# Expert table read once a tile, another order of gating and routing around the last shared batch

### Which function is being tuned?

```python
# x, f: (4, 512, 512); cond: (4, 128); everything float32
y  = bi_wkv(x, f, f, L0_cond_w, L0_cond_u, cond)    # forward and reverse scan along T, quotient num / den,
                                                    # times sigmoid(x) * (0.8 + 0.2 * tf)
# layer 0: eight experts, one for each token, and a shared expert
logits = y @ router_w                               # (2048, 8)
e, score = argmax(logits), sigmoid(max(logits))
moe    = (silu(ys @ gate_w[e]) * (ys @ up_w[e])) @ down_w[e]      # ys = y * score
shared = (silu(y @ s_gate) * (y @ s_up)) @ s_down
x = x + moe + shared
# layer 1: the same quotient with L1_cond_w and L1_cond_u and with the new x under the sigmoid, then
x = x + bitlinear(gelu(bitlinear(y1, w1)), w2)      # ternary weights, 8-bit activations, d_ff = 2048
```

### What does the change do?

In the first part, batches 1 and 2 (`middle(k)`) gate one row group a step: VectorE no longer does groups 2 and 3 of a batch in one step, the inversion of a batch's first two steps stands ahead of `gate_t`, and in the last step both `gate_t` and `hidden` stand ahead of the inversion. The logits of the last batch move from the head of row group 12 to between the down products of batch 2: after tiles 8 and 9; their rows are turned inside tile 10's down product, and the counts inside tile 11's. VectorE runs `route_2` ahead of `gate_t(12)`. ScalarE copies two down banks between the first two `xe_load`, and those of tiles 14 and 15 ahead of loads 2 and 3. `rows_turned(0)` and `(1)` come before the inversion of their step. In the second part TensorE reads a slot's two table entries once, one slot or more ahead, where it read them before each of the three products. In the third part the third `gelu` of a tile moves ahead of the first rescaling of the tile before, and the largest value is taken over three quarters and one quarter of a row instead of two halves.

```diff
+        def middle(k):
+            return 4 <= k < NT - 4
         def gated_in(z):
             k = z - FIRST
-            if not 0 <= k < NT or k % 4 == 3:
+            if not 0 <= k < NT or k % 4 == 3 or middle(k):
                 return []
...
@@ scalar, first part
                     act.wait_ge(s_stat, NU)
                     xe_load(0)
-                    xe_load(1)
                     down_copy(NT - 4)
                     down_copy(NT - 3)
-                if 4 <= k < NT and c == 0:
+                    xe_load(1)
+                if k == NT - 4:
+                    logit_copy(k // 4)
                     down_copy(k - 2)
-                if c in (1, 2) and 0 <= k < NT:
+                if 0 <= k < NT and (c in (1, 2) or c == 3 and middle(k)):
                     gate_tanh(k)
+                if c == 3 and middle(k):
+                    ytok_copy(k)
...
                 if 4 <= k < NT - 4 and c == 0:
+                    down_copy(k - 2)
                     down_copy(k - 1)
...
                 if z == NCH + FIRST:
+                    down_copy(NT - 2)
+                    down_copy(NT - 1)
                     xe_load(2)
                     xe_load(3)
-                    down_copy(NT - 2)
-                    down_copy(NT - 1)
...
@@ scalar, second and third part
+                if n is not None and n + 1 < 2 * NCH:
+                    source(n + 1)
                 if s + 4 < NS:
                     xe_load(s + 4)
-                if n is not None and n + 1 < 2 * NCH:
-                    source(n + 1)
...
+                if t < NT:
+                    gelu(t, 2)
                 if t >= 1:
                     scale_2(t - 1, 0)
                 if t + 2 < NT:
                     scaled_1(t + 2)
-                if t < NT:
-                    gelu(t, 2)
...
@@ tensor
-            def down(*tiles):
+            def down(*tiles, amid=None):
...
+                if amid:
+                    amid()
                 j = KF - 1
...
+            def counts():
+                pe.wait_ge(s_wsum, 1)
+                mm(MPS[:, 384:386], ones[:], wsum[:], start=True, stop=True)
+                pe.wait_ge(s_oh, 1)
+                mm(MPS[:, 128:256], upper, rt[:, 5, :], start=True, stop=True)
+                mm(MPS[:, 256:384], ones[:], rt[:, 5, :], start=True, stop=True).then_inc(s_cum, 1)
...
-                if k == NT - 4:
-                    down(k - 1)
-                    logit_rows(b)
...
                     else:
-                        down(4 * b + 2)
+                        pe.wait_ge(s_yq, 4 * B)
+                        logits(B - 1)
+                        down(4 * b + 2, amid=lambda: logit_rows(B - 1))
+                        down(4 * b + 3, amid=counts)
...
-            def e_weights(s):
-                return pe.value_load(tabi[0:1, 1, s:s + 1], min_val=0, max_val=WE)
-
-            def e_loaded(s, m):
-                pe.wait_ge(s_wl[m], pe.value_load(tabi[0:1, 0, s:s + 1], min_val=16, max_val=16 * E))
+            entry = {}
+            def e_entry(s):
+                entry[s] = (pe.value_load(tabi[0:1, 1, s:s + 1], min_val=0, max_val=WE),
+                            pe.value_load(tabi[0:1, 0, s:s + 1], min_val=16, max_val=16 * E))
 
             def e_gate(s):
-                at = e_weights(s)
-                e_loaded(s, 0)
+                at, loaded = entry[s]
+                pe.wait_ge(s_wl[0], loaded)
...
             pe.wait_ge(s_tab, 1)
+            e_entry(0)
+            e_entry(1)
...
                 if s + 1 < NS:
                     e_up(s + 1)
+                if s + 2 < NS:
+                    e_entry(s + 2)
                 e_down(s)
...
@@ vector
+                if middle(k):
+                    if k % 4 == 0:
+                        invert(n)
+                        logits(k // 4)
+                        gate_t(k)
+                    elif k % 4 == 1:
+                        hidden(k - 1)
+                        invert(n)
+                        gate_t(k)
+                        hidden(k)
+                    elif k % 4 == 2:
+                        gate_t(k)
+                        invert(n)
+                        hidden(k)
+                    else:
+                        gate_t(k)
+                        hidden(k)
+                        invert(n)
+                    quotient(n)
+                    continue
...
                     route_in()
+                    route_2(dve, st, v_)
                 if ks:
                     gate_t(ks[0])
-                if k == NT - 4:
-                    route_2(dve, st, v_)
+                if k == NT - 1:
+                    rows_turned(0)
+                    rows_turned(1)
                 if n is not None:
                     invert(n)
...
             def largest(t, h):
-                dve.wait_ge(s_gelu, 4 * t + 2 * h + 2)
-                st.mark(v_.tensor_reduce(S(a, 8 + h), gel[:, a, h * 1024:(h + 1) * 1024], AX.X, ALU.max,
+                dve.wait_ge(s_gelu, 4 * t + 3 + h)
+                st.mark(v_.tensor_reduce(S(a, 8 + h), gel[:, a, 3 * h * 512:(3 + h) * 512], AX.X, ALU.max,
```

More of the change, by code:

```diff
@@ L837, in _ @@
                 if 0 <= k < NT and c == 0:
-                    logit_copy(k // 4)
-                    if k == NT - 4:
+                    if k < NT - 4:
+                        logit_copy(k // 4)
+                    else:
                         down_copy(k - 1)
@@ L847, in _ @@
                     ytok_copy(t)
-                if 0 <= k < NT - 4 and c == 2:
+                if 0 <= k < 4 and c == 2:
                     gate_tanh(k + 1)
@@ L1020, in _ @@
                 yb = y0T[:, b % 2]
-                if c == 0:
+                if c == 0 and b < B - 1:
                     pe.wait_ge(s_yq, 4 * (b + 1))
@@ L1038, in _ @@
                     logit_rows(b)
[L1039 to L1044, removed]
                 tiles = ytok_tiles(k)
@@ L1083, in e_up @@
             def e_up(s):
-                at = e_weights(s)
-                e_loaded(s, 1)
+                at, loaded = entry[s]
+                pe.wait_ge(s_wl[1], loaded)
                 pe.wait_ge(s_h, NT + s)
@@ L1094, in e_down @@
             def e_down(s):
-                at = e_weights(s)
-                e_loaded(s, 2)
+                at, loaded = entry[s]
+                pe.wait_ge(s_wl[2], loaded)
                 pe.wait_ge(s_ehT, s + 1)
@@ L1341, in _ @@
                     hidden(ks[1])
-                if k == NT - 1:
-                    rows_turned(0)
-                    rows_turned(1)
                 if n is not None and z >= NCH:
```

### Where does the old version spend its time?

How to read it: one execution, slowest core, us unless ns; L and a number is a source line. 1 busy time by engine, 2 the same in 40 slices (tenths; PEclk the granted TensorE clock), 3 DMA queues, 4 the chain that set the end, 5 groups by cost and what they waited for, 6 DMA issues and landing times.

```text
span 641.4 us, 7070 instructions
## 1 busy us (share of the span) xinstructions
PE 561.4 (88%) x1762; PEld 258.6 (40%) x1762; DVE 482.1 (75%) x627; ACT 334.0 (52%) x542; POOL 338.5 (53%) x330
## 2 busy tenths in 40 slices
PE   0008999999999979989999999999999877999996
PEld 0003444444445424434444444444444333444443
DVE  5897997997975768998899999621211178999983
ACT  5264654745632143556565533244651379898872
POOL 5876575774842757666778775611204843433200
PEclk9999999999999989999999999999999979999999
DMA  6547367255300654375658975996413954775753
GB/s 234 167 139 250 121 224 246 99 185 209 125 23 34 225 183 131 103 208 166 190 157 249 296 237 145 283 324 213 126 61 66 171 100 90 128 136 129 158 108 114
DMA packets 85669, 105.14 MB, mean 164 GB/s; under 512 B 44608, under 2 KB 56512, under 8 KB 82176
## 3 DMA queue, kind: packets, MB, share of 16 engines
q1 hardware_dynamic: 59440, 67.98, 34.7%
q0 software_dynamic: 9488, 24.39, 16.0%
q10 hardware_dynamic: 16704, 12.33, 6.5%
HBM read 72.43 MB, written 22.54 MB: 148 GB/s over the span
## 4 chain that ended last, share of the span: by engine, by line
PE 63%; DVE 11%; issue 9%; POOL 9%; ACT 5%; DMA 2%; ACTq 1%; POOLq 0%; DVEq 0%
PE bank L1066 21%; PE bank L1108 11%; PE bank L1176 8%; PE bank L1142 7%; PE bank L1050 4%; PE bank L985 4%; DVE both L1230 3%; PE bank L1033 3%; PE bank L964 3%; POOL both L580 2%; DVE fwd L1209 2%; POOL src L568 2%; POOL slot_rows L619 2%; DVE fwd L1212 1%; POOL both L585 1%
## 5 line engine op out<-in xcount | busy, mean ns | idle before, releaser
L1066 PE MATMUL bank<-wexp,work 128*128 x368 | 167.4, 599 | 4.6 <-issue 4.6
L1230 DVE RECIPROCAL both<-both 128x512 f32<-128x512 f32 x32 | 107.1, 3348 | 7.9 <-POOL both L580 7.9
L1066 PEld LDWEIGHTS bank<-wexp,work 128*128 128x128 f32 x368 | 68.9, 192 | 84.2 <-issue 84.2
L568 POOL TENSOR_TENSOR src<-src,kT 128x512 f32<-128x512 f32 x32 | 41.3, 1289 | 92.2 <-ACT src L706 83.4
L1108 PE MATMUL bank<-wexp,work 128*128 x184 | 82.7, 593 | 0.0
L1256 DVE SCALAR_TENSOR_TENSOR work<-work,bank 128x512 f32<-128x512 f32 x39 | 26.5, 680 | 66.7 <-ACT work L725 66.5
L1142 PE MATMUL bank<-region,wexp 128*128 128x512 bf16 x256 | 60.4, 388 | 5.2 <-ACT wexp L899 4.1
L1033 PE MATMUL bank<-region,wexp 128*128 128x512 f32 x128 | 60.1, 614 | 0.0
L1176 PE MATMUL bank<-region,wexp 128*128 128x512 bf16 x256 | 57.9, 379 | 1.6 <-DVE wexp L1424 1.6
L1050 PE MATMUL bank<-region,wexp 128*128 128x512 f32 x128 | 57.6, 593 | 0.0
L725 ACT ACTIVATE work<-bank 128x512 f32<-128x512 f32 x39 | 23.1, 592 | 59.1 <-PE bank L1066 31.3
(11 more groups left out here) (160 smaller groups left out, 969.7 us busy)
## 6 DMA issues: line engine op xcount, KB each, us to landing
wexp<-in_expert_w_dram SPq DMA_DIRECT2D x24, 1024.0 KB, 6.0
slot_rows<-work SPq DMA_DIRECT2D x24, 256.0 KB, 4.0
work<-slot_rows ACTq DMA_DIRECT2D x92, 64.0 KB, 3.7
slot_out<-work ACTq DMA_DIRECT2D x23, 256.0 KB, 4.4
kT<-in_ft_dram SPq DMA_DIRECT2D x19, 256.0 KB, 2.6
tx<-in_xt_dram SPq DMA_DIRECT2D x16, 256.0 KB, 2.8
work<-in_w1t_dram SPq DMA_DIRECT2D x16, 256.0 KB, 3.1
work<-in_w2t_dram SPq DMA_DIRECT2D x16, 256.0 KB, 3.9
```

The source lines that it names most:

```text
L568: g.tensor_tensor(out=src[:, 1], in0=src[:, 0], in1=kT[:, n % 3], op=ALU.mult).then_inc(s_pre, 1)
L1066: last = mm(ps[:, :], xeT[:, s % 2, k, :], wexp[:, bass.ds(at + (m_ * KC + k) * F, F)], start=k == 0, stop=k == KC - 1)
L1230: v_.reciprocal(h_den, h_den).then_inc(s_rec, 1)
```

### How fast was the old version?

| | before |
|---|---|
| median of 3 runs | 642.1 us |
| the profiled execution | 643.17 us, span 641.4 us |
| TensorE busy | 561.4 us (88%) |
| TensorE's wait ahead of its first product (line 1000) | 50.6 us |
| VectorE, ScalarE, GpSimd busy | 482.1, 334.0, 338.5 us |
| TensorE busy, 80 to 150 us | 68.58 of 70 us, granted clock 1.00 |
| TensorE busy, 150 to 220 us | 69.21 of 70 us, granted clock 1.00 |
| TensorE busy, 220 to 290 us | 60.76 of 70 us, granted clock 0.93 |
| TensorE busy, 330 to 480 us | 148.79 of 150 us, granted clock 1.00 |
| TensorE busy, 480 to 641 us | 146.04 of 161 us, granted clock 0.98 |

### Faster or slower?

Change in run time: -0.31%.

The changed kernel takes 639.86 us (median of 20 runs, 637.89 to 642.25), the kernel before 641.84 us (20 runs, 639.55 to 644.79). The ratio is 0.9969, with a 95% interval of 0.9956 to 0.9983: about 2 us faster, 0.3%. The profiled execution took 639.81 us, with a span of 638.0 us; that of before lay 1.3 us above its median, so the two spans differ by more (3.4 us) than the medians do.

The account below looks back on a forecast made before the run. The prediction took TensorE to bound the kernel. Its terms, 7.3 - 0.7 + 3 + 0.5, made about 10 us; with 3 us taken off for the second part it forecast 635 us, range 630 to 641.

Parts of the forecast that it names:

- the last quotient 3 us sooner: Gating of the batches: VectorE's new order should bring the batch's last quotient some 3 us sooner.
- 0.7 us of new wait: TensorE needs the batch's last quotient one or two products earlier; counted as 0.7 us against the gain.
- The earlier logits: With earlier counts, and positions ahead of the gating, they let the first scatter start about 4 us before its 204.18 us.
- The forecast's own way to the other side: Late last quotient, 3.5 us idle at early logits, clock falls, later wait stays, rescaling delayed: about 646 us; slower chance 0.08.
- The wait for the down bank and its slow stretch: TensorE's 4.4 us wait for ScalarE's copy, then 12 records in 8.25 instead of 5.31 us: 7.3 us to go.
- the 1.9 us of the forecast: ScalarE's down copies: putting one row load behind them covers about 1.9 us of TensorE's wait for the down bank.
- The table reads: Second part's expert products: reading ahead takes 3 us of 4.6 us issue waits, perhaps part of 1.8 us at 284.75.
- The second part, 3 us taken off: Quotients also come from VectorE and GpSimd, which gain only 4 us; TensorE may wait near 270 to 300 us.
- The third part, 0.5 us: End of the kernel: the shorter last maximum saves about 0.5 us.

### Why was the prediction wrong?

It said 635 us, 1.1% faster, with a range of 630 to 641 us; measured were 639.86 us, 0.3% faster. The time lies in the range and the direction was right, but the gain is 2 us of the 7 us forecast.

**The step that failed: that VectorE's new order brings the last quotient 3 us sooner, so that TensorE gets only 0.7 us of new wait.** The forecast gave no row for the 3 us. The first step of a batch does win them: with the inversion ahead of `gate_t` and without `hidden`, VectorE began the second step's scans at 154.19 us, where before it was 156.88 us. They don't reach the batch's end. In the second step VectorE's inversion waited 5.2 us (1.2 us before) for a denominator that stands on GpSimd behind a source, on ScalarE behind a `tanh`, and that behind TensorE's gate product; in all eight profiles this inversion in batch 2 starts 17.8 us after TensorE's logits of that batch, so VectorE's earlier arrival only made the wait longer. And `hidden` of the last row group, moved behind the last scans, ran at 185.56 us where it had run at 178.59 us, so TensorE's down products waited for it in both batches, 1.66 and 1.37 us. The wait in batch 1 made batch 2 begin late, with TensorE's logits at 147.14 instead of 145.76 us, and so the last quotient came 1.7 us later, at 189.54 instead of 187.82 us. In place of 0.7 us of new wait TensorE had 5.0 us: 1.66, 1.37, and 2.00 us ahead of the last logits.

**This is the main cause of the outcome: gating batches 1 and 2 one row group a step costs 2.7 to 3.6 us, and that took back most of what the other parts gave.** In the three profiled kernels with this gating the logits of batches 1 and 2 stand 48.40 to 48.41 us apart on TensorE, in the five without it 46.08 to 46.10 us. With the gating and the moved logits both put back, the changed kernel took 636.39 us; with the logits alone put back it took 639.97 us, and with the gating alone put back 637.17 us, against 639.86 us. The gating and the moved logits with their counts, put alone into the kernel before, made it slower, 644.88 us against 642.03 us. That within the gating it is `hidden` that counts is read from rows and was not tried by itself: of the 2.3 us by which the period grew, 2.0 us lie between the start of batch 1's down products and the next logits (16.02 against 13.99 us), where the 1.66 us wait is.

**The earlier logits.** The first scatter was forecast 4 us earlier and came 2.9 us later (207.11 against 204.18 us). One row had been enough to see why nothing could be won: in the kernel before, VectorE writes the last quotient from 187.82 to 188.51 us, and TensorE's logits start at 188.56 us. They were already bound by their operand, so the scatter could only gain behind them. Moving them ahead of TensorE's remaining down products turned those from useful filling into work behind a wait: TensorE waited 2.00 us for the quotient, and 3.69 us where the gating was put back. The forecast's own way to the other side (a late quotient, an idle of about 3.5 us, a slow clock behind it) happened in this place. The six records behind the wait took 4.52 us where the like six took 2.74 us, so some 1.8 us came on top of the wait of 2.00 us; the granted clock of 188 to 200 us was 0.86 in the mean here and 1.00 before. The Trainium skill's page "TensorE: Matmul & The Clock Gate", section "What's actually happening", says that a gate passes the array's clock at either 1.2 or 2.4 GHz, by how busy the array has recently been. The trace agrees: the mean clock fell behind waits of 1.37 and 2.00 us.

The counts ahead of batch 3's gating, and the positions ahead of `gate_t`, did not bring the scatters forward either. From the start of the logits to the first scatter it took 15.62 us before, 16.82 us in the changed kernel and 15.13 us in the kernel before with only gating, logits and counts changed, where the records behind the wait were not slow (2.84 us). So the earlier counts are worth 0.5 us at best, and the clock took more than that back.

**The wait for the down bank and its slow stretch, 7.3 us.** Both went, as forecast: the wait of 4.4 us is not in the profile after, and the twelve records take 5.39 instead of 8.25 us. But the wait went for another reason than an earlier scatter. With the logits moved, the gate product of row group 12 stands behind the counts instead of ahead of them, and TensorE comes to this place 30.6 us after the first scatter, where it came 26.7 us after it before: that covers 3.8 of the 4.4 us. The rest is covered by the row loads, which start 22.3 us after the first scatter instead of 26.6 us; why they do was not looked at. All three kernels with moved logits are without the wait, with either order of the loads and with either gating, and all five with the logits in their old place have it, 2.4 to 4.4 us. So most of this was TensorE coming later, and what was won here had been lost ahead of it. With the logits in their old place, the new order of the loads took the wait to 2.4 us, 2 us less, as the 1.9 us of the forecast say; at the end of the kernel 0.7 us of it were seen, within the uncertainty.

**The table reads, 3 us and perhaps a part of 1.8 us.** Right: alone they made the kernel 3.5 us faster (638.54 against 642.03 us), and the waits put down to issue ahead of the gate and up products went. This one part is larger than the gain of the whole change.

**The second part, 3 us taken off.** The direction was right. From 260 to 300 us VectorE is busy for 39.6 to 39.7 of 40 us before and after, and the transpose of VectorE for slot 2 moves with the first scatter: 204.18 and 257.37 us before, 207.11 and 260.07 us after, 2.9 and 2.7 us. TensorE's transposes that wait for ScalarE near 283 us follow, from 282.52 to 285.12 us. TensorE itself came into the second part no earlier: its first gate product there starts 145.87 us behind the logits of batch 1, 145.48 us before.

**The third part, 0.5 us.** It gave nothing. Start and end of it in the changed kernel:

```profile
512.14 0.58 PE L973 MATMUL bank<-identb,wexp 128*128 128x128 bf16 x4 [5.28 <-DVE wexp L1432]
...
625.21 1.89 PE L1194 MATMUL bank<-region,wexp 128*128 128x512 bf16 x8 [0.70 <-DVE wexp L1461]
```

From the first transposes to the end of the span it takes 125.9 us, 125.8 us before (515.61 to 641.4 us). The other three kernels with the changed third part took 125.6 to 125.8 us, and of the three others without it two took 125.8 us and one 127.5 us, with a slow product near its start (4.92 instead of 3.62 us). In the end the rounding comes later, and a wait of 0.29 us has become 0.70 us.

The sum as the runs give it: table reads -3.5 us, gating and moved logits together +2.8 to +3.5 us, the rest -2.1 us (636.39 against 638.54 us, with overlapping intervals), together -2.1 to -2.8 us, where -2.0 us were measured. Of the rest only the down bank's wait was looked at by itself.

### What carries over to other kernels?

Before an operation is moved up in one engine's order, look at whether its start coincides with the end of its last operand: if it does, as the logits did to 0.05 us, only the producer can bring it forward, and what stood ahead of it as filling becomes work behind a wait. An engine taken off one wait earlier gains only as far as the next wait that goes around through the other engines; follow the chain through a whole period (here a batch) and compare the period, which was 46.1 or 48.4 us and told more than any single wait. And a wait that goes because its engine arrives later is not a gain to be added to the others.

### What did the runs show of the hardware?

The first gate product, behind TensorE's 50.6 us of waiting, took a different time in each profiled execution with the same instructions: 5.86 us before, 4.75 us in the changed kernel, and 4.27 to 5.89 us in the six others. In the kernel before and the changed one:

```profile
52.43 5.86 PE L1033 MATMUL bank<-region,wexp 128*128 128x512 f32 x8
```

```profile
52.59 4.75 PE L1049 MATMUL bank<-region,wexp 128*128 128x512 f32 x8
```

The shift is there in what follows: TensorE's logits of batch 1 start at 98.74 us in the changed kernel and at 99.68 us before. So 0.9 us of the 3.4 us between the two spans is likely from there and not from the change. The Trainium skill's page "TensorE: Matmul & The Clock Gate", section "What's actually happening", says that the number of matmuls that run cold at the start varies from run to run of the same kernel. These traces agree, with a spread of 1.6 us; it is probably a part of the 4.4 and 5.2 us by which the 20 runs of the changed kernel and of the kernel before differ.

An idle of TensorE did not always slow the products behind it. With 2.00 us ahead of the last logits, six records took 4.52 us in the changed kernel and 2.84 us in the kernel before with only the gating and the logits changed (granted clock of 188 to 200 us 0.86 and 1.00). Ahead of the down products, 2.37 us in the changed kernel with gating and logits put back were followed by twelve records in 5.39 us, and 2.50 us in the kernel before with the table read once and the new order of loads by 7.00 us. What decides between the two was not tried, and a forecast of such a piece should be given as a chance, not as a sum.
